# Two gathers of a recommendation tower handed to SyncE's and ScalarE's queues, row by row, and x in quarter transfers

## The edit

Table 2 of the last group of 128 rows (15) is now fetched by SyncE's queue and table 2 of group 14 by ScalarE's, in 128 transfers of one row (64 bytes) each; the row numbers are loaded into registers four at a time. `FETCHES` says how many rows are issued at each place of the two programs. GpSimd leaves out these two gathers. Each load of x is split into four of a quarter of the columns. The transposes of the last two units wait for the fetched rows too.

```diff
+X_LOADS = 4
+FETCHED = {"sp": (STEPS * SUB - 1, 2), "act": (STEPS * SUB - 2, 2)}
+FETCHES = {"sp": [4, 8, 12, 12, 12, 12, 28, 40], "act": [32, 16, 8, 4, 8, 8, 8, 8, 8, 8] + [4] * 5}
+ACT_PLACES = [None] * 3 + [(name, u) for u in range(WHOLE - 1) for name in "by"] + [("b", u) for u in range(WHOLE - 1, BY_CHUNK[0] - 1)]
...
+        def fetch(name, queue, engine, place):
+            g, t = FETCHED[name]
+            n, first = GATHERED.index(t), sum(FETCHES[name][:place])
+            if place == 0:
+                queue.wait_ge(fetch_ids_in[name], 16)
+            for p in range(first, first + FETCHES[name][place], 4):
+                _, four = nc.values_load_multi_w_load_instructions(fetch_ids[name][0:1, p:p + 4], engines=(engine,), min_val=0,
+                                                                   max_val=VOCAB[t] - 1,
+                                                                   skip_runtime_bounds_check_because="the DMA checks its own bounds")
+                for j, row in enumerate(four):
+                    queue.dma_start(e_nat[p + j:p + j + 1, g, n * D:(n + 1) * D], T[f"tbl_{t}"][bass.ds(row, 1), :]).then_inc(fetched[name], 16)
...
-                sp.dma_start(xp[c][s % 2][:], src.to_broadcast([rows, times, HALF_H * W])).then_inc(x_in[c][s % 2], 16)
+
+                wide = HALF_H * W // X_LOADS
+                for q in range(X_LOADS):
+                    sp.dma_start(xp[c][s % 2][:, q * wide:(q + 1) * wide],
+                                 src[:, :, q * wide:(q + 1) * wide].to_broadcast([rows, times, wide])).then_inc(x_in[c][s % 2], 16)
...
                 load_x(c, 1)
+            fetch("sp", sp, mybir.EngineType.SP, 0)
...
             load_x(2, 1)
+            fetch("sp", sp, mybir.EngineType.SP, 1)
...
                     load_x(c, s)
+                fetch("sp", sp, mybir.EngineType.SP, s)
...
-                        gather(SUB * s + at // P, t, gathered_chunk[u][c])
+                        if (SUB * s + at // P, t) not in FETCHED.values():
+                            gather(SUB * s + at // P, t, gathered_chunk[u][c])
...
+            fetch("act", act, mybir.EngineType.Activation, 0)
             for g in range(4):
                 keep(0, g)
             copy_al()
             copy_sel()
+            fetch("act", act, mybir.EngineType.Activation, 1)
             copy_c()
+            fetch("act", act, mybir.EngineType.Activation, 2)
...
                 for name, of in emptied_in(u):
+                    if (name, of) in ACT_PLACES:
+                        fetch("act", act, mybir.EngineType.Activation, ACT_PLACES.index((name, of)))
                     empty(name, of)
...
-                    dve.wait_ge(x_in[c][s % 2], 16 * (s // 2 + 1))
+                    dve.wait_ge(x_in[c][s % 2], 16 * X_LOADS * (s // 2 + 1))
```

More of the change, by code:

```diff
@@ L112 @@
 assert set(E_WINDOWS[0][:4]) == set(LAST_GATHERS[0]) and all(c > 0 for c in meets([10, 11, 12, 7, 8])) and meets([14]) == [2]
+FETCHED = {"sp": (STEPS * SUB - 1, 2), "act": (STEPS * SUB - 2, 2)}
+FETCHES = {"sp": [4, 8, 12, 12, 12, 12, 28, 40], "act": [32, 16, 8, 4, 8, 8, 8, 8, 8, 8] + [4] * 5}
+ACT_PLACES = [None] * 3 + [(name, u) for u in range(WHOLE - 1) for name in "by"] + [("b", u) for u in range(WHOLE - 1, BY_CHUNK[0] - 1)]
+assert len(ACT_PLACES) == len(FETCHES["act"])
+assert all(sum(rows) == P and not any(n % 4 for n in rows) for rows in FETCHES.values())
 def uses_of(u):
@@ L191, in interaction_tower @@
         dense = sb("dense", [DENSE_AT[-1] + D, B + N1 // 2])
+        fetch_ids = {name: sb(f"{name}_fetch_ids", [1, P], I32) for name in FETCHED}
         ids = sb("ids", [P, STEPS * SUB, NT], I32)
@@ L249, in interaction_tower @@
         gathered_chunk = {u: [sem(f"gathered{u}_{c}") for c in range(3)] for u in BY_CHUNK}
+        fetched = {name: sem(f"{name}_fetched") for name in FETCHED}
+        fetch_ids_in = {name: sem(f"{name}_fetch_ids_in") for name in FETCHED}
         dense_in = sem("dense_in")
@@ L308, in _ @@
             sp.dma_start(vectors[:], T["vectors"]).then_inc(vectors_in, 16)
+            for name, (g, t) in FETCHED.items():
+                sp.dma_start(fetch_ids[name][:], T["ids"][g * P:g * P + P, t:t + 1].rearrange("p o -> o p"),
+                             allow_slow_non_contiguous=True).then_inc(fetch_ids_in[name], 16)
             for n in range(2):
@@ L603, in transpose_chunk @@
                 s, at, wd = UNITS[u]
+                group = SUB * s + at // P
                 for landed in range(c + 1):
-                    pe.wait_ge(gathered_chunk[u][landed], 16 * len(LAST_GATHERS[landed]))
+                    pe.wait_ge(gathered_chunk[u][landed], 16 * sum((group, t) not in FETCHED.values() for t in LAST_GATHERS[landed]))
+                    for name, (g, t) in FETCHED.items():
+                        if g == group and t in LAST_GATHERS[landed]:
+                            pe.wait_ge(fetched[name], 16 * P)
                 dst, full = fill(f"e{c}", u)
```

## What the kernel has to compute

```python
e = jnp.stack([tbl_0[ids[:, 0]], ..., tbl_15[ids[:, 15]]], axis=1)      # 2048 x 16 x 16
A = jnp.repeat(e_as_x0, 16, axis=1)
Bm = jnp.repeat(r_x0, 39, axis=2).reshape(2048, 624, 16)
z = jnp.einsum('bnh,bnd,nk,khd,kd->bkh', A, Bm, alpha, w, hv[..., 0])
h = jnp.concatenate([z.reshape(2048, -1), dense_ctx], axis=1)
h = jnp.maximum(h @ W_top1 + b_top1, 0.0)
h = jnp.maximum(h @ W_top2 + b_top2, 0.0)
y = h @ W_top3
```

## Baseline

| | before |
|---|---|
| median of 3 runs | 409.5 us (409.21 to 411.8) |
| profiled execution | 409.68 us, span 407.8 us |
| TensorE busy | 220.7 us (54%) |
| GpSimd busy | 155.0 us (38%) |
| VectorE busy | 146.7 us (36%) |
| ScalarE busy | 54.6 us (13%) |
| DMA | 44.12 MB in 36,477 packets |

### Profiler output for the unedited kernel

How to read it: one execution, slowest core, us unless ns; L and a number is a source line. 1 busy time by engine, 2 the same in 40 slices (tenths; PEclk the granted TensorE clock), 3 DMA queues, 4 the chain that set the end, 5 groups by cost and what they waited for, 6 DMA issues and landing times. The chain is left out here.

```text
span 407.8 us, 4929 instructions
## 1 busy us (share of the span) xinstructions
PE 220.7 (54%) x2082; PEld 146.7 (36%) x2082; DVE 146.7 (36%) x158; ACT 54.6 (13%) x154; POOL 155.0 (38%) x164
## 2 busy tenths in 40 slices
PE   0773211111121212210012899999998999999997
PEld 0531000000000000000001555567484888888785
DVE  4855100000000000000000699992948665555532
ACT  3000200000000000000200032113121222222233
POOL 5777777777777777777710000000000000000000
PEclk9997555555555555555555599999999999999999
DMA  6799930000000000000000033499999977280000
GB/s 152 256 351 310 230 110 6 6 6 6 7 7 7 6 6 6 7 7 7 6 2 0 2 103 113 130 259 310 323 226 298 297 197 246 70 243 4 2 2 0
DMA packets 36477, 44.12 MB, mean 108 GB/s; under 512 B 26684, under 2 KB 30024, under 8 KB 33224
## 3 DMA queue, kind: packets, MB, share of 16 engines
q1 hardware_dynamic: 30800, 41.36, 34.3%
q0 software_dynamic: 5120, 1.32, 4.0%
q10 hardware_dynamic: 536, 1.13, 0.9%
HBM read 38.52 MB, written 5.28 MB: 107 GB/s over the span
## 5 line engine op out<-in xcount | busy, mean ns | idle before, releaser
L356 POOL DMA_INDIRECT e_nat<-in_tbl_dram,ids x160 | 154.8, 968 | 51.1 <-issue 48.5
L569 PE MATMUL bank<-late,small_parts 125*64 125x512 bf16 x216 | 49.8, 456 | 108.3 <-issue 55.2
L512 DVE TENSOR_SCALAR late<-x_odd,const 125x2048 bf16<-125x2048 f16 x54 | 37.6, 747 | 195.6 <-remote 192.2
L569 PEld LDWEIGHTS bank<-late,small_parts 125*64 125x64 bf16 x216 | 20.8, 124 | 133.9 <-issue 82.6
L536 DVE TENSOR_TENSOR prod<-x_even,bank 128x1024 f32<-128x1024 f32 (+1 forms) x30 | 45.3, 1572 | 26.6 <-issue 25.2
L536 DVE TENSOR_TENSOR prod<-x_odd,bank 128x1024 f32<-128x1024 f32 (+2 forms) x31 | 45.4, 1524 | 25.4 <-issue 25.4
L579 PE MATMUL bank<-prod,small_parts 128*32 128x256 bf16 (+1 forms) x60 | 16.2, 340 | 66.3 <-issue 66.1
L647 PE MATMUL bank<-prod,c_all 128*32 128x128 f32 (+1 forms) x960 | 44.4, 313 | 4.7 <-DVE prod L536 4.3
L676 PE MATMUL bank<-z,late 128*128 128x128 f32 (+1 forms) x192 | 32.6, 315 | 3.2 <-ACT z L421 3.0
L579 PEld LDWEIGHTS bank<-prod,small_parts 128*32 128x32 bf16 (+1 forms) x60 | 4.7, 99 | 76.5 <-issue 76.5
L647 PEld LDWEIGHTS bank<-prod,c_all 128*32 128x32 f32 x960 | 24.8, 109 | 19.7 <-DVE prod L536 9.4
(11 more groups left out here) (40 smaller groups left out, 121.2 us busy)
## 6 DMA issues: line engine op xcount, KB each, us to landing
x_even<-x_by_f SPq DMA_DIRECT2D x12, 1024.0 KB
x_odd<-x_by_f SPq DMA_DIRECT2D x12, 1024.0 KB, 9.6
x_by_f<-x_t SPq DMA_DIRECT2D x32, 160.0 KB
x_nat<-in_r_x_dram SPq DMA_DIRECT2D x8, 624.0 KB
e_nat<-in_tbl_dram,ids POOLq DMA_INDIRECT x160
x_odd<-idx SPq DMA_DIRECT2D x4, 512.0 KB
prod<-in_sel_a_dram SPq DMA_DIRECT2D x1, 1280.0 KB
x_odd<-idx ACTq DMA_DIRECT2D x2, 512.0 KB, 4.1
```

What stands on the lines that cost most here:

```text
L356: nc.gpsimd.indirect_dma_start(e_nat[:, g, n * D:(n + 1) * D], None, T[f"tbl_{t}"], bass.IndirectOffsetOnAxis(ap=ids[:, g, t:t + 1], axis= ...
L512: nc.vector.tensor_scalar(onehot[n % NOH][0:VP, :], idx[DENSE.index(t)][0:VP, :], vocab_row[0:VP, row:row + 1], None, ALU.is_equal).then_i ...
L569: ins = nc.tensor.matmul(LOOKUP_BANK[pair][g][64 * side:64 * side + 64, :], parts, onehot[n % NOH][0:VP, g * 512:(g + 1) * 512], start=c = ...
```

## Expected

GpSimd's gathers bound the first half, TensorE the time from 240 us. 409.5 - 1.8 (gathers) + 0.5 (ScalarE's rows) = 408.2 us, stated as 407.8 us as the slow pace might end more abruptly; range 403.5 to 412 us.

## Timing with the edit

The edit cost 5.8% of the run time.

The changed kernel takes 433.1 us (median of 10 runs, 430.98 to 435.34) against 409.3 us (406.24 to 412.43): a ratio of 1.058, 95% interval 1.053 to 1.062. It is 24 us slower.

What follows compares the result with a forecast made beforehand.

Steps and rivals of the forecast that it cites:

- when the last rows start: SyncE's last 40 rows start at about 358 us, take 20 to 30 us and just fit before 389.6 us.
- the price of the quarter transfers: Loads of x on SyncE's queue: four transfers move the same bytes, so nothing gained or lost, despite 72 more transfers.
- The path to slower: Last 40 rows end near 400 us, tail waits 10 us: 418 us; slower by over 1% had chance 0.16.
- ScalarE's eights: ScalarE's later groups of eight rows, 2 us plus number loads, fit before second- and third-layer copies; 0.5 us against the gain.
- ScalarE's first 32 rows: At the kernel's start, ScalarE's 32 first row transfers fit into its idle time before 44 us.
- TensorE's slow stretch: From 63.9 us TensorE starts one matmul every 2.80 us, read as coupled to GpSimd's gathers, by what unknown.
- The 1.8 us of gain: First half: two gathers fewer save 2.5 us, less some 0.7 us for one TensorE matmul done at the quicker pace.
- The premise for the second half: From 240 us on TensorE is busy 95% of the time, so only what delays TensorE costs time.

## Review

### Why the prediction was wrong

The forecast was 407.8 us, within 403.5 to 412 us, with 16% for slower by over 1%. Measured were 433.1 us.

**The main cause.** The changed kernel is slower because SyncE's queue can't issue quarter transfers of x and single rows of a table in the time it has, so the last forty rows leave it between 386.1 and 408.4 us, and TensorE, which needs them from 394.5 us on, waits 14.9 us and then runs at a granted clock of 0.50 until 418 us. Together that is 19.5 us of the 24: 15.2 us from the first copy of z to the last group's first transpose, and 4.3 us from there to the end. Of the rest 5.5 us come from eight of ScalarE's rows, less 0.9 us by which the first half was shorter. It takes both parts of the change. With x whole and all rows fetched by hand the kernel took 414.5 us, with the quarter transfers alone 411.4 us, with SyncE's rows given back to GpSimd 417.5 us, and with every transfer of the change kept but 68 of SyncE's rows issued before the busy stretch 415.9 us. In none of them did the tail show a delay like that.

**The step that failed: when the last rows start.** The prediction had SyncE's last forty rows start at about 358 us and take 20 to 30 us, so that they "just fit" ahead of 389.6 us, where TensorE needs them. The length was right, 22.3 us; the start was 386.1 us. It took the start from the kernel before, where the last load of x is issued at 356.7 us, right when VectorE frees the buffers. In the changed kernel SyncE is late for that, and later with each step of 256 rows: its loads of x for the third step begin 5.0 us later than before, those for the last 23.8 us later, of which 4.6 us are the later first copy of z. Each step adds twelve rows (some 6 us) and has quarter transfers that take 8.0 to 9.2 us where the three whole transfers took 1.8 to 3.9 us; ahead of the last loads stand 28 rows that take 15.1 us. With x whole the loads stayed 4.8 to 5.8 us later than before in every step, and the forty rows ran from 363.0 to 385.5 us, in time.

**The step behind it: the price of the quarter transfers.** "Four x transfers move the same bytes: nothing gained or lost" counted bytes. The prediction itself named 0.51 to 0.81 us for an issue and 72 more of them, 37 to 58 us, and never put them into SyncE's timeline together with 128 rows. Alone they cost nothing that can be told (411.4 us, ratio 1.002, interval 0.998 to 1.006); added to a queue that has little slack left they do.

**The path to slower was named.** The prediction gave slower by over 1% a chance of 16%, and as the likeliest way the last forty rows ending near 400 us, with the tail waiting 10 us: 418 us. That has the right place and the right wait, but not the reason. It had the rows too expensive (0.8 us each and 1 us per group of four numbers; measured 0.56 us with the numbers), it kept the early start, and it left out the clock: the granted clock was 0.50 after the idle 15 us, and matmuls that took 1.79 us before took 3.41 us. The Trainium skill, "TensorE: Matmul & The Clock Gate", Part 1, describes a fast and an idle level of 2.4 and 1.2 GHz, the idle one being the default; the trace agrees, with 1.00 before the wait and 0.50 behind it.

**ScalarE's eights: right nearly everywhere, wrong at one place.** The prediction put 0.5 us against all of ScalarE's rows, looking at the copies of the dense layers. There they do fit: from the first copy of z to the last group's first transpose the three kernels without a late tail and with ScalarE's rows at their places took 127.3 to 127.8 us, against 128.1 us before. But eight rows stand between the copies of the coefficients and those of the looked-up rows, which were back to back before. They take 4.0 us; TensorE waits 3.5 us for the copies, where it waited 0.6 us, and then runs thirty matmuls partly at the lower clock, 6.69 us for 4.13 us. With these eight moved to the start, and SyncE's rows left to GpSimd both times, the kernel went from 417.5 us to 412.4 us. That term is 4.4 to 5.5 us, about ten times its forecast.

**ScalarE's first 32 rows don't fit before 44 us.** They took 48.5 us, from 9.3 to 57.7 us, 1.52 us a row where sixteen later ones took 0.55 us each, and TensorE's slow stretch began earlier: its granted clock was 0.50 from 30 us on, before the change from 38 us on, and ScalarE's first copies of looked-up rows moved from 44.2 us to 127.8 us. Most of that is made up when the gathers end. The copies of the coefficients come at 237.8 us in the kernel before and at 237.0 to 240.8 us in the five kernels with these 32 rows. What these rows cost in the end is open: with the eight costly rows moved and SyncE's rows left to GpSimd the kernel still took 412.4 us, a ratio of 1.0065 to the kernel before (interval 1.0039 to 1.009).

**The 1.8 us of gain can't be found.** GpSimd ended 2.0 us earlier, but the copies of the coefficients came only 0.9 us earlier in the changed kernel and later than before in all other runs with rows on ScalarE. Whether two gathers fewer would gain anything without hand-fetched rows in their place was not tried. What couples TensorE's slow stretch to the gathers is still open; no run here changes the gathers alone. The premise for the second half, TensorE busy 95% of the time from 240 us on, was a little high: 157.5 of 168 us, 94%.

### What to carry to other kernels

Before work is moved to a queue that looks idle, its whole timeline has to be written down behind the change: every issue with its price, from the last moment at which the queue still waits for somebody. Waits that vanish, as SyncE's 18.7 us did here, say that a queue has no slack left, but not that it costs time: with 68 rows moved ahead SyncE waited only 1.9 us for VectorE, and TensorE lost nothing at the end, as the last issue was out at 370 us. What decides is whether the last issue leaves before its result is needed. And an engine that copies results for TensorE has no free time between two copies that TensorE waits for, however low its busy share.

### What the runs showed of the hardware

Issuing a row by hand was dear while GpSimd gathered: ScalarE needed 1.52 us a row from 9 to 58 us, and SyncE, where its rows were put there, 4.3 us a row from 122 to 203 us (19 rows in 81.2 us), against 0.55 and 0.56 us later. With forty rows in place of 32 at the start, ScalarE's issues took 108.4 us instead of 42.1 us, and its first copies came at 160.7 us instead of 128.0 us. In the kernel before TensorE, at 2.80 us a matmul in the same stretch, is slowed too, so whatever is shared there is not one engine's queue; the runs don't say what it is.

The clock made two waits of TensorE dearer than the waits themselves: 15 us of waiting cost 4.3 us more behind it, and 3 us of extra waiting at 241 us cost 1.4 to 2.6 us more, in four kernels alike (thirty matmuls in 5.50 to 6.69 us instead of 4.13 us).
